# Four places in a long one-core kernel: the split of B and C in the selective scan, the end of each scanned sequence, causal attention on chunks of the needed width, and multi-head attention whose blocks overlap

## The diff under test

In the scan, the third bf16 part of B and C is no longer subtracted by VectorE into its place: GpSimd subtracts it into a buffer `low`, and ScalarE copies it. At the end of a sequence all seven sigmoid gates come first (stored over `u`), then one table of ScalarE serves the rest, where the inverse root is exp(-ln/2) in place of a square root and a VectorE reciprocal; banks and buffers are doubled. In layer 2 the chunk on the diagonal has the width `(j + 1) * TILE`. In a3 the normalised rows go through device memory, a block's projections, splits (now by GpSimd) and turned heads are made during heads 0 to 5 of the block before, heads run on across blocks, QT is doubled, maxima use two PSUM banks throughout, PT has four slots, and V products come in groups of four key tiles. The loops over blocks and heads are unrolled.

```diff
-def layer_norm(k, tag, eps_value):
-    nc, X, N, ps = k.nc, k.X, k.normed(), k.ps
+def layer_norm(k, tag, eps_value, keep=True):
+    nc, X, ps = k.nc, k.X, k.ps
+    N = k.normed() if keep else None
...
+                    def step(t, s, tail):
+                        sp.wait_ge(done.s, done.at(t + 1))
+                        sp.dma_start(k.n_rows[ds(t, 1)].rearrange("a c t -> (a c) t"), out[:, s, :]).then_inc(stored[s].s, 16)
...
+        def width(I, j, c):
+
+            return CH if c < I else (j + 1) * TILE
...
+                            w = width(I, j, c)
+                            dst, src = row[:, s, c * CH:c * CH + w], ps[0:TILE, 2 * s + c % 2, 0:w]
...
+                    def weigh(I, j, c, s, g):
...
-                            first, last = c == 0 and t == 0, c == I and t == TPC - 1
+                        count = width(I, j, c) // TILE
+                        for t in range(count):
+                            first, last = c == 0 and t == 0, c == I and t == count - 1
...
-                            for t in range(TPC):
+                            for t in range(width(I, j, c) // TILE):
...
+                    def values(I, h):
+                        pool.wait_ge(tok_copied.s, (b * NI + I + 1) * TPC)
+                        pool.wait_ge(oh_ready.s, oh_ready.at(head0(b, I, h) - 1))
+                        pool.sem_inc(passed.s, 1)
+                        g.tensor_copy(Vh[:, h % 2, 0:(I + 1) * TPC, 0:D],
+                                      V[:, 0:(I + 1) * TPC, h, :]).then_inc(vh_ready.s, 1)
+
+                    def split_tokens(I, pair):
+
+                        it = b * NI + I
+                        n = it * 8 + pair * 4
+                        flat = lambda t: t[:, 2 * pair:2 * pair + 2].rearrange("p t a c -> p (t a c)")
+                        q, p0, p1, p2 = flat(qk), flat(part[0]), flat(part[1]), flat(part[2])
+                        pool.wait_ge(stacked.s, stacked.at(it * 2))
+                        pool.wait_ge(tok_copied.s, it * TPC + 2 * pair + 2)
+                        pool.sem_inc(passed.s, 1)
+                        g.tensor_copy(p0, q).then_inc(split.s, 1)
+                        pool.wait_ge(split.s, split.at(n + 1))
+                        g.tensor_tensor(q, q, p0, ALU.subtract).then_inc(split.s, 1)
+                        pool.wait_ge(split.s, split.at(n + 2))
+                        pool.sem_inc(passed.s, 1)
+                        g.tensor_copy(p1, q).then_inc(split.s, 1)
+                        pool.wait_ge(split.s, split.at(n + 3))
+                        g.tensor_tensor(p2, q, p1, ALU.subtract).then_inc(split.s, 1)
+
+                    def stack_parts(I, a):
+
+                        it = b * NI + I
+                        pool.wait_ge(split.s, split.at(it * 8 + 8))
+                        pool.wait_ge(turned.s, turned.at(it * H))
+                        pool.sem_inc(passed.s, 1)
+                        for r in range(6):
+                            ins = g.tensor_copy(stack[a][:, :, :, r * D:(r + 1) * D],
+                                                part[(Q_PARTS, K_PARTS)[a][r]][:, :, a, :].rearrange("p t (h d) -> p t h d", d=D))
+                        ins.then_inc(stacked.s, 1)
+
+                    split_tokens(0, 0)
+                    split_tokens(0, 1)
+                    stack_parts(0, 0)
+                    stack_parts(0, 1)
+                    values(0, 0)
...
-                        v.tensor_copy(ncs[:], N[:, ds(b * L + I * CH, CH)]).then_inc(ncs_ready.s, 1)
-                        dve.wait_ge(tok_done.s, it + 1)
-                        flat = lambda t: t[:].rearrange("p t a c -> p t (a c)")
-                        v.tensor_copy(flat(part[0]), ps[0:TILE, 0:TPC, 0:2 * C]).then_inc(hi_done.s, 1)
-                        dve.wait_ge(hi_done.s, it + 1)
-                        restf = rest.rearrange("p t a c -> p t (a c)")
-                        v.tensor_tensor(restf, ps[0:TILE, 0:TPC, 0:2 * C], flat(part[0]), ALU.subtract).then_inc(qk_read.s, 1)
-                        dve.wait_ge(qk_read.s, it + 1)
-                        v.tensor_copy(flat(part[1]), restf).then_inc(mid_done.s, 1)
-                        dve.wait_ge(mid_done.s, it + 1)
-                        v.tensor_tensor(flat(part[2]), restf, flat(part[1]), ALU.subtract).then_inc(lo_done.s, 1)
-                        dve.wait_ge(lo_done.s, it + 1)
-                        for a, parts in enumerate((Q_PARTS, K_PARTS)):
-                            for r in range(6):
-                                for t in range(TPC):
-                                    ins = v.tensor_copy(stack[a][:, t, :, r * D:(r + 1) * D],
-                                                        part[parts[r]][:, t, a, :].rearrange("p (h d) -> p h d", d=D))
-                        ins.then_inc(stacked.s, 1)
                         for h in range(H):
-                            dve.wait_ge(turned.s, it * H + h + 1)
-                            v.tensor_copy(QT[0:ROWS, h, :], bank16(3 + h % 4)[0:ROWS, 0:CH]).then_inc(q_out.s, 1)
-
...
+                            hn = head0(b, I, h)
+                            ahead = after(I, h, 2)
+                            if ahead is not None:
+                                units = range(4 * (ahead[0] + 1))
+                                if h == 0 and I > 0:
+                                    reduces(*ahead, units[:4])
+                                    add_to_x(I - 1)
+                                    reduces(*ahead, units[4:])
+                                else:
+                                    reduces(*ahead, units)
+                                max_parts(*ahead)
                             dve.wait_ge(folded.s, hn + 1)
...
+                    def tokens_out(I, t):
+                        it = b * NI + I
+                        act.wait_ge(tok_done.s, it * TPC + t + 1)
+                        act.wait_ge(split.s, split.at(it * 8))
+                        nc.scalar.activation(qk[:, t, :, :].rearrange("p a c -> p (a c)"), ps[0:TILE, t % 2, 0:2 * C], ACT.Copy)
+                        nc.scalar.activation(V[:, I * TPC + t, :, :], ps[0:TILE, t % 2, 2 * C:3 * C].rearrange("p (h d) -> p h d", d=D),
+                                             ACT.Copy).then_inc(tok_copied.s, 1)
...
-                        def e_values(h, e, s):
-
-
-                            pe.wait_ge(p_ready.s, p_ready.at(pair0(b, I, h) + e + 1))
-                            if e == 0:
-                                pe.wait_ge(vh_ready.s, it * H + h + 1)
-                                pe.wait_ge(oh_ready.s, oh_ready.at(it * H + h))
-                            q0 = CH // 2 if e == 2 * I + 1 and I > 0 else 0
-                            for t in range(2):
-                                kt = 2 * e + t
-                                c0 = TILE * max(kt - 4 * I, 0) if I > 0 else 0
-                                col = VC * (kt % 4)
-                                ins = nc.tensor.matmul(ps[col:col + VC, 7, c0:CH], Vh[:, s, kt, :], PT[:, e % 2, t, c0 - q0:CH - q0],
-                                                       start=(kt < 4), stop=(kt >= 4 * I), skip_group_check=True)
-                            ins.then_inc(pv_done.s, 1)
-
...
+                    def quad_values(I, h, n):
+
+                        pe.wait_ge(p_ready.s, p_ready.at(pair0(b, I, h) + 2 * n + 2))
+                        if n == 0:
+                            pe.wait_ge(vh_ready.s, head0(b, I, h) + 1)
+                            pe.wait_ge(oh_ready.s, oh_ready.at(head0(b, I, h)))
+                        for kt in range(4 * n, 4 * n + 4):
+                            e = kt // 2
+                            q0 = CH // 2 if e == 2 * I + 1 and I > 0 else 0
+                            c0 = TILE * (kt - 4 * I) if n == I > 0 else 0
+                            col = VC * (kt % 4)
+                            slot = (2 * (h % 2) * (I + 1) + e) % 4
+                            ins = nc.tensor.matmul(ps[col:col + VC, 7, c0:CH], Vh[:, h % 2, kt, :],
+                                                   PT[:, slot, kt % 2, c0 - q0:CH - q0],
+                                                   start=(n == 0), stop=(n == I), skip_group_check=True)
+                        ins.then_inc(quad_done.s, 1)
+
...
+                            for n in range(I + 1):
+                                late = n == at == I
+
+                                def next_scores(e):
+                                    if n < I:
+                                        e_scores(I, h, 2 * n + 2 + e)
+                                    elif ahead is not None:
+                                        if e == 0:
+                                            pe.wait_ge(qm_ready.s, head0(b, *ahead) + 1)
+                                        e_scores(*ahead, e)
+
+                                def maxima(j):
+                                    if two is not None:
```

(198 more changed lines are left out.)

507 lines of the change are left out of this document (228 added, 279 removed).

## The program it belongs to

```python
# layer 1: selective scan, 4 directions, 256 channels, 16 states; then
def step(h, inp):
    ut, dt, bt, ct = inp
    h = jnp.exp(dt[..., None] * A4) * h + (dt * ut)[..., None] * bt[:, :, None, :]
    return (h, jnp.einsum('bkdn,bkn->bkd', h, ct))
y = (y - mu) * jax.lax.rsqrt(var + LN_EPS) * ln_w + ln_b
y = y * jax.nn.silu(z)
out = y @ W_out.T
# layer 2: causal attention with one head of 128, over 3136 tokens
scores = jnp.einsum('bqu,bku->bqk', q, k) / jnp.sqrt(T) + NEG * (1.0 - causal)
context = jnp.einsum('bqk,bku->bqu', jax.nn.softmax(scores), v)
# layer 3: causal attention with 8 heads of 16, over 3136 tokens
t = t + _L3_attn_ref(_ln_t(t), L3_attn_w_attn, L3_attn_w_proj)
```

## Where the time went without the edit

| | before |
|---|---|
| median of 3 runs | 16900.88 us |
| profiled execution, its own time | 16904.68 us |
| span of the profile | 16902.9 us |
| TensorE busy | 12347.7 us (73%) |
| VectorE busy | 10566.6 us (63%) |
| ScalarE busy | 7000.3 us (41%) |
| GpSimd busy | 5494.1 us (33%) |
| mean granted TensorE clock | 0.828 of full |

### One profiled run, no edit

One profiled execution on the slowest core, in us unless ns is written; L12 is line 12 of the kernel. 1 busy time (PEld: TensorE's weight loads), 2 busy tenths in 40 slices (PEclk: granted clock), 3 DMA queues, 4 the chain that ended last, 5 costly groups with the idle time before them and its releaser, 6 DMA issues. The chain is left out here.

```text
span 16902.9 us, 256854 instructions
## 1 busy us (share of the span) xinstructions
PE 12347.7 (73%) x73520; PEld 6002.9 (36%) x73520; DVE 10566.6 (63%) x15591; ACT 7000.3 (41%) x14256; POOL 5494.1 (33%) x3681
## 2 busy tenths in 40 slices
PE   8957775777577757777888878978888888744444
PEld 4523332333233323334655233333333333322323
DVE  6689988998899989995544455555555555300000
ACT  5645544554355535553333133434434334422222
POOL 0058875888488848880000000000000000000000
PEclk9979887998799979998998888988888888855555
DMA  0023322333133313330000000000000000000000
GB/s 20 2 64 88 87 74 56 87 87 80 49 89 87 85 45 87 88 88 4 1 1 2 0 1 1 1 1 1 1 1 1 1 1 1 1 2 2 2 2 17
DMA packets 409133, 551.67 MB, mean 33 GB/s; under 512 B 48705, under 2 KB 407497, under 8 KB 408010
## 3 DMA queue, kind: packets, MB, share of 16 engines
q1 hardware_dynamic: 408106, 538.80, 12.3%
HBM read 525.77 MB, written 12.85 MB: 32 GB/s over the span
## 5 line engine op out<-in xcount | busy, mean ns | idle before, releaser
L1682 PE MATMUL ps<-l_hC,ident 128*128 128x392 f32 x8192 | 3505.7, 558 | 666.4 <-POOL l_hC L1941 437.3
L1941 POOL TENSOR_TENSOR l_hC<-l_G,l_Cs 128x784 f32<-128x784 f32 x2048 | 3555.1, 1752 | 556.6 <-PE ps L1682 364.2
L2047 DVE TENSOR_TENSOR_SCAN l_G<-ps,l_G 128x786 f32<-128x786 f32 x2048 | 3625.3, 1783 | 13.3 <-POOL l_G L1925 13.0
L1821 ACT ACTIVATE ps<-l_dt,l_A 128x392 f32<-128x392 f32 x4096 | 2247.6, 580 | 2521.5 <-DVE l_G L2047 2508.6
L945 DVE TENSOR_REDUCE a_maxes<-ps 112x1 f32<-112x448 f32 (+3 forms) x3584 | 1949.3, 577 | 1004.2 <-PE ps L1072 669.2
L1018 ACT ACTIVATE a_PT<-ps 112x896 f32<-112x896 f32 (+1 forms) x1792 | 1569.4, 877 | 1769.7 <-PE ps L1095 1340.8
L1682 PEld LDWEIGHTS ps<-l_hC,ident 128*128 128x128 f32 x8192 | 1591.4, 210 | 1988.3 <-POOL l_hC L1941 953.8
L1436 PE MATMUL ps<-rnn_y,rnn_v 128*32 128x4 f32 x25088 | 907.5, 205 | 1215.2 <-ACT rnn_y L1415 1150.5
L1118 PE MATMUL ps<-a_PT,a_Vh 112*32 112x448 f32 (+3 forms) x7168 | 1680.6, 541 | 1.5
L2027 DVE TENSOR_TENSOR l_G<-l_dtu,ps 128x784 f32<-128x784 f32 x1536 | 1460.6, 951 | 212.0 <-PE ps L1659 171.6
L897 POOL TENSOR_TENSOR a_junk<-a_zero 112x1 f32<-112x1 f32 x224 | 66.7, 298 | 4568.8 <-ACT a_oT L1033 3512.5
(11 more groups left out here) (313 smaller groups left out, 16389.7 us busy)
## 6 DMA issues: line engine op xcount, KB each, us to landing
l_Cs<-l_bc_rows SPq DMA_DIRECT2D x2048, 196.0 KB, 3.0
l_Bs<-l_bc_rows SPq DMA_DIRECT2D x512, 196.0 KB, 3.2
ld_xin<-in_x_dram SPq DMA_DIRECT2D x28, 224.0 KB, 2.8
l_bc_rows<-l_projs SPq DMA_DIRECT2D x128, 49.0 KB, 2.7
out_dram<-st_out SPq DMA_DIRECT2D x28, 224.0 KB, 2.5
a_bias<-in_rpb_laid_dram SPq DMA_DIRECT2D x1, 868.0 KB
a_masks<-in_causal_masks_dram SPq DMA_DIRECT2D x1, 784.0 KB
l_spread_dt<-in_spread_bc_dram SPq DMA_DIRECT2D x1, 768.0 KB
```

The costliest lines, as they stand in the source:

```text
L1682: nc.tensor.matmul(ps[:, Y_BANK + ct, 0:CS], k.ident[:], hC[:, n % HCS, ct, :], start=(n == 0), stop=(n == NS - 1)).then_inc(y_done.s, 1)
L1821: ins = nc.scalar.activation(cts(a_buf(n % 2))[:, ct, :], dt[:, p, ct, :], ACT.Exp, scale=A[:, kk, ct, n:n + 1])
L1941: nc.gpsimd.tensor_tensor(hC[:, n % HCS], cts(G[:, n]), Cs[:, n % CSS, :].unsqueeze(1).to_broadcast([C, CT, CS]), ALU.mult).then_inc(hc_re ...
L2047: v.tensor_tensor_scan(run(G[:, n], kk), run(a_buf(n % 2), kk), run(G[:, n], kk), 0.0, ALU.mult, ALU.add).then_inc(scan_done.s, 1)
```

## Expected

Each stage had its own limit: VectorE then GpSimd in the scan, latency at a sequence's end, TensorE in the eight-head stage. Savings 410 + 170 + 105 + 800 = 1485 us from 16901 gave 15416, say 15420 us, range 14950 to 15900 us.

## Measured

The kernel now needs 8.7% less time.

The kernel takes 15437.52 us, the median of three runs from 15429.75 to 15451.53 us; before it was 16900.88 us. The ratio is 0.9135, with a 95% interval from 0.9115 to 0.9156, so 1,463 us are gone. The profiled execution has a span of 15449.7 us.

A forecast was written before the change was run, and what follows sets the result against it.

The forecast's parts named there:

- four terms: Whole kernel: scan 410, end of a sequence 170, layer 2 105 and eight-head stage 800 us, summing to 1485 us saved.
- Eight-head stage, forecast 800 us: Eight-head stage, bounded by TensorE: grouped V products save about 700 us, idle time perhaps 350 us, 250 us come back.
- idle term: Eight-head stage: waits of a block's start go under the heads of the block before, idle time falls by perhaps 350 us.
- its waits: Eight-head stage: waits for maxima in two banks, which with a lower clock give back 250 us.
- the lower clock: Eight-head stage: a lower clock, which with waits for maxima in two banks gives back 250 us.
- The price of 700 us for the grouping: Eight-head stage: V products in groups of four should nearly halve their 1578 us, saving about 700 us.
- Scan, forecast 410 us: Scan: VectorE loses the low part's 4.7 us per chunk; 48 us becomes 44.8 us, 3.2 us times 128 chunks.
- a floor of 43.6 us by GpSimd's load: Scan: GpSimd's 42.7 us per chunk plus a subtraction of about 0.9 us; a chunk cannot fall below 43.6 us.
- End of a sequence, forecast 170 us: End of a sequence: mostly latency; seven reciprocals go and blocks overlap more, 112 us becomes 70 us, 4 times 42.
- Layer-2 attention, forecast 105 us: Layer 2: the diagonal chunk loses 3/8 of its width, 9.4% of the work, with TensorE busy 1255 of 1490 us.
- The way to slower: Eight-head stage and scan: GpSimd's 560 new operations and scan subtraction pay 4.7 us for sharing, 18650 us; slower, chance 0.03.
- its own rival: The strongest way to slower: the 4.7 us is paid for sharing with GpSimd, kernel 18650 us; slower, chance 0.03.

## Afterwards

### Why the prediction was right in its sum, and where its terms were not

The forecast was 15,420 us, the sum of four terms, and 15,437.5 us were measured. That the time agrees so closely is luck: two wrong terms cancel. The scan gave some 260 us less than forecast and the eight-head stage some 200 us more.

**The main cause of the measured outcome** is the eight-head stage, which fell from 4,859 to 3,856 us, 1,003 of the 1,463 us. TensorE bounds it, and the products with V, each on one group of 32 columns of TensorE's array, went from two column groups side by side to four: their busy time fell from 1,681 to 938 us for the same 7168 instructions. With the products put back in pairs, and all the rest of the change kept, the kernel took 16,272 us, 835 us more. The Trainium skill, in "TensorEngine Tiling (Array Packing)", section Key Properties, says that tiles of the array operate independently and can run matmuls in parallel; the trace agrees, with 8 records of V products in 0.96 us where 4 took 0.95 us.

The grouping does not do this by itself. Four kernels give the eight-head stage:

| eight-head stage, us | old order of blocks | blocks overlapped |
|---|---|---|
| V products in pairs | 4859 | 4682 |
| V products in fours | 4714 | 3856 |

Each half alone saves 145 and 177 us, both together 1,003 us. Overlap alone moves the start of a block into heads where TensorE is already full (4,092 us busy of 4,594 us). There the grouping pays in full: 848 us less of TensorE's work is 826 us less of the stage. In the old order of blocks, 609 us less of V products is only 145 us less of the stage. The blocks' starts and the time between blocks (1,337 of 4,859 us before) stay as they are, and the heads lost only 146 us. Within the heads the cause is only partly settled. Two things are measured: TensorE waited 215 us for VectorE's row maxima ahead of their score products, instead of 63 us, and the granted clock was 0.79 over the stage against 0.86 before and 0.89 after. At full clock these heads were faster by a fifth, 13.4 exponentials in 20 us against 11.2, but little of them ran at full clock. Filler products on TensorE raised the clock to 0.82 only and cost 127 us. What keeps the clock up and the waits short in the overlapped kernel and not in this one stays open. One rival was not tested: the column "blocks overlapped" holds all the rest of the stage's change too, also another order of score products and maxima around each group of four, and no run took that order alone.

**Eight-head stage, forecast 800 us, measured 1,003 us.** The forecast took 700 us from the V products and 350 us from idle time, and gave 250 us back for waits for maxima and a lower clock. The V products gave 742 us. TensorE's busy times over exactly this stage, before and after, and its line for the maxima's score products after (102 us of idle time ahead of it before):

```profile
9703.70:14562.40 4858.70, 4172.06 (x21305) 1757.46 (x21305) 2731.13 (x7174) 1990.45 (x2690) 176.24 (x449) 0.86 0.00 1
9262.10:13118.20 3856.10, 3297.03 (x21305) 1630.47 (x21304) 2373.91 (x5467) 2075.15 (x3026) 474.32 (x784) 0.89 0.02 5
L1150 PE MATMUL ps<-a_KT,a_QT 96*112 96x448 bf16 (+3 forms) x3584 | 1289.7, 383 | 225.2 <-DVE a_maxes L1008 119.1 <-ACT a_KT L1066 43.4 <-ACT a_V L1060 18.3
```

TensorE's idle time fell from 687 to 559 us, 128 us. The forecast's idle term and its waits came at nearly their sizes: idle time ahead of a block's first products and some others fell by 355 us (292 to 102 us ahead of the stacked parts alone), and 227 us came back, 104 us ahead of the V products, as waits for exponentials, and 123 us ahead of the maxima's score products, 57 us of it as waits for VectorE's maxima. The step that missed is the lower clock: the clock rose from 0.86 to 0.89, and TensorE's busy time fell by 875 us, 133 us more than the V products gave. The products of a block's start shortened most (the projections to q, k and v from 792 to 551 ns each). So 742 + 355 - 227 + 133 gives the 1,003 us. The price of 700 us for the grouping was right only together with the overlap, which the forecast did not say.

**Scan, forecast 410 us, measured about 154 us** (the layer's 368 us less 214 us at the ends). This is the step that failed outright: VectorE's subtraction of the low part was to save its whole 4.7 us per chunk, down to 44.8 us, just above a floor of 43.6 us by GpSimd's load. Two things were wrong in it. The first is the start of the sum: it took a chunk as 48 us, from 25 chunks in 1200 us, but the first sequence's 32 chunks took 1489.9 us, 46.6 us each. From there 44.8 us would have been worth 1.8 us per chunk, 230 us. Counted this way, the start makes some 180 of the missing 256 us. The second is that the chunk went to 45.5 us, not to 44.8: the 4.7 us were mostly not work but a wait, and did not go with the operation. In the timeline of the kernel before, VectorE's low part starts inside a run of GpSimd operations without a gap and ends 0.4 us after the run:

```profile
1515.31 3.51 POOL L1941 TENSOR_TENSOR l_hC<-l_G,l_Cs 128x784 f32<-128x784 f32 x2
...
1516.11 4.93 DVE L2001 TENSOR_TENSOR l_bc<-l_projs,l_bc 32x392 bf16<-32x392 f32 x1
...
1518.77 1.84 POOL L1925 TENSOR_TENSOR l_G<-l_dtu,l_Bs 128x784 f32<-128x784 f32 x1
1521.07 0.97 DVE L2027 TENSOR_TENSOR l_G<-l_dtu,ps 128x784 f32<-128x784 f32 x1
```

Of the 25 low parts between 1200 and 2400 us, 17 took 4.9 to 7.1 us, each through a run of three or four GpSimd operations (the one already running counted), and ended 0.4 us after it; the other 8 took 0.56 to 1.3 us.

After the change the next operation on VectorE with two inputs in SBUF, the correction of e, waits in its stead. In the timeline of the kernel after it starts inside such a run and ends 0.8 us before the run's last operation does. That one, GpSimd's own subtraction, takes 1.66 us instead of 0.92 us, its shortest, and is held up by it:

```profile
1733.89 5.75 DVE L2153 SCALAR_TENSOR_TENSOR l_e<-l_dtu,l_e 128x784 f32<-128x784 f32 x1
1735.31 1.83 POOL L2077 TENSOR_TENSOR l_G<-l_dtu,l_Bs 128x784 f32<-128x784 f32 x1
1737.10 1.70 POOL L2093 TENSOR_TENSOR l_hC<-l_G,l_Cs 128x784 f32<-128x784 f32 x1
1738.76 1.66 POOL L2055 TENSOR_TENSOR l_low<-l_projs,l_bc 96x392 bf16<-96x392 f32 x1
1739.56 0.96 DVE L2174 TENSOR_TENSOR l_G<-l_dtu,ps 128x784 f32<-128x784 f32 x1
```

So the correction went from 1.1 to 3.3 us and took back 2.2 of the 4.7 us; the idle time ahead of B products (VectorE's products of B with the input) and scans took 1.5 us more (212 to 342 us and 13 to 80 us over 128 chunks), and the wait that stood ahead of the low part, 0.5 us, went with it. 4.7 + 0.5 - 2.2 - 1.5 leaves 1.5 us, less the correction's own new idle time of 0.3 us: about 1.2 us, as measured. With the low part alone put back on VectorE the kernel took 159 us more, and the correction was back at 1.1 us. GpSimd's load was not what held the chunk at 45.5 us: without its new subtraction the kernel took the same time (15,432 us). Whether a chunk could pass below 43.6 us no run shows; with the correction left out as its only change, a chunk of the kernel after took some 1.4 us less, about 44.1 us. The Trainium skill, in "SBUF — State Buffer", section Who interferes with whom, says that a VectorE instruction with two SBUF inputs contends with a GpSimd instruction that reads SBUF, and that the port pair they share is an exclusive lock. The trace agrees: both operations have both inputs in SBUF and range from 0.56 to 7.7 us and from 0.95 to 5.9 us, while the B products, which read PSUM, stay at 0.95 us beside the same GpSimd operations. VectorE's instruction did not get its turn after the one GpSimd instruction that was running: it waited through up to four, three of which started after it.

**End of a sequence, forecast 170 us, measured about 214 us.** The mechanism was right and its size too small: an end takes 61 us instead of the 70 forecast, and took 114 us before.

**Layer-2 attention, forecast 105 us, measured 97 us.** The mechanism was right: TensorE's busy time fell by 94 us in this stage (1,190 to 1,097 us). The 9.4% of the work that was cut would be 118 us of the 1,255 us that the forecast names, and it gives no reason for the step down to 105 us.

**The way to slower** had its premise right and its sum wrong. The 4.7 us were indeed paid for sharing with GpSimd, but GpSimd's 560 new operations did not pay them: its splits and copies in the eight-head stage took 0.6 to 1.2 us each and 388 us in all, its new subtraction in the scan took 1.3 us in the mean, and VectorE's maxima, which read PSUM alone, kept their 577 ns. The forecast of the scan's gain did not use this premise: it counted as work what its own rival called the price of sharing.

### What to carry to other kernels

Where a stage has one nearly full engine, hiding work under it and cutting its work can be worth far more together than apart: here each alone gave 145 and 177 us, both about 1,000 us. Price them together, and test each alone to learn whether their gains add up. Before a term is summed, take its starting value from the same view as its end value: a chunk taken as 48 us that was 46.6 us made the larger part of the scan's missing gain here. Before the whole duration of an operation is counted as a gain, read from the timeline whether it is work or a wait for another engine; here most of the wait for a shared port passed on to the next operation that needs it.

### What the runs showed of the hardware that was not expected

Four V products of 32 columns each, eight records, took TensorE 0.96 us, the time of two: the array's four column groups ran side by side at fp32 with no loss. A subtraction of 32x392 elements on VectorE took between 0.56 and 7.7 us beside a busy GpSimd, and 4.7 us in the mean; it waited through whole runs of GpSimd instructions, not through one. And a faster kernel was granted less: with the V products in fours, in the old order of blocks, the mean granted clock of the stage fell from 0.86 to 0.79, and rose again to 0.89 with the blocks overlapped.
